# The order and pace of weight and activation loads at the start of an expert stage

**Profiler page.** One profiled execution on the slowest core, in us unless ns is written; L12 is line 12 of the kernel. 1 busy time (PEld: TensorE's weight loads), 2 busy tenths in 40 slices (PEclk: granted clock), 3 DMA queues, 4 the chain that ended last, 5 costly groups with the idle time before them and its releaser, 6 DMA issues. The chain is left out here.

```text
span 893.7 us, 15160 instructions
## 1 busy us (share of the span) xinstructions
PE 789.7 (88%) x5521; PEld 713.2 (80%) x5521; DVE 578.7 (65%) x1334; ACT 409.9 (46%) x740; POOL 159.4 (18%) x161
## 2 busy tenths in 40 slices
PE   7669999999999899999999988986179979999698
PEld 7558888898898888888888887875179979999564
DVE  3677858868868767867867875645035535544487
ACT  3573464464465365465464554423044435444111
POOL 0304003023023022122122130013000000000374
PEclk9969999999999899999999999997589989999889
DMA  7549103413413303313313216207826552111155
GB/s 276 172 160 321 36 25 106 143 48 106 142 48 107 134 32 130 107 59 129 108 59 121 105 48 261 94 36 291 321 83 213 199 169 91 48 47 47 44 175 171
DMA packets 51167, 111.97 MB, mean 125 GB/s; under 512 B 5641, under 2 KB 25498, under 8 KB 48290
## 3 DMA queue, kind: packets, MB, share of 16 engines
q1 hardware_dynamic: 40010, 80.47, 25.9%
q0 software_dynamic: 5376, 25.17, 7.8%
q10 hardware_dynamic: 5720, 5.51, 1.8%
HBM read 61.33 MB, written 49.81 MB: 124 GB/s over the span
## 5 line engine op out<-in xcount | busy, mean ns | idle before, releaser
L944 PE MATMUL ps_pv<-v_rows,att 128*128 128x96 f32 x1024 | 136.5, 279 | 8.8 <-ACT att L526 8.2
L944 PEld LDWEIGHTS ps_pv<-v_rows,att 128*128 128x128 f32 x1024 | 128.5, 197 | 13.0 <-ACT att L526 7.4
L706 DVE TENSOR_REDUCE rowmax<-ps_s 128x2 f32<-128x512 f32 x128 | 87.9, 688 | 36.9 <-PE ps_s L900 36.9
L526 ACT ACTIVATE att<-ps_a 128x512 f32<-128x512 f32 x128 | 75.3, 593 | 56.3 <-PE ps_a L925 56.1
L833 PE MATMUL ps_mm<-early,xt_or_ght 128*128 128x512 f32 x180 | 82.6, 459 | 15.5 <-DVE xt_or_ght L640 11.5
L1300 DVE CAST hid_hi<-hid_f 128x256 fp32r<-128x256 f32 x118 | 34.8, 295 | 94.9 <-ACT hid_f L1236 94.3
L446 POOL TENSOR_TENSOR sq<-qkraw 128x512 f32<-128x512 f32 x32 | 34.9, 1090 | 299.0 <-ACT qkraw L504 298.9
L835 PE MATMUL ps_mm<-early,xt_or_ght 128*128 128x512 f32 x180 | 72.9, 405 | 0.0
L834 PE MATMUL ps_mm<-early,xt_or_ght 128*128 128x512 f32 x180 | 72.8, 405 | 0.0
L168 POOL DMA_INDIRECT slots_scratch<-gh_tok,slot_idx x32 | 36.9, 1154 | 160.0 <-DVE slot_idx L160 150.8
L925 PE MATMUL ps_a<-stacks 100*128 100x256 f32 x256 | 58.6, 311 | 1.7 <-DVE stacks L767 1.1
(11 more groups left out here) (293 smaller groups left out, 2077.2 us busy)
## 6 DMA issues: line engine op xcount, KB each, us to landing
split_scratch<-half_split SPq DMA_DIRECT2D x44, 512.0 KB, 2.9
half_src<-in_e_w SPq DMA_DIRECT2D x40, 256.0 KB, 3.4
ring_late<-split_scratch POOLq DMA_DIRECT2D x8, 1024.0 KB, 10.3
early<-split_scratch POOLq DMA_DIRECT2D x7, 1024.0 KB, 5.8
y_scratch<-gh_tok SPq DMA_DIRECT2D x1, 6400.0 KB, 22.9
early<-split_scratch SPq DMA_DIRECT2D x6, 1024.0 KB, 12.8
gh_tok<-slots_scratch SPq DMA_DIRECT2D x21, 256.0 KB, 2.7
y_scratch<-y_slots ACTq DMA_DIRECT2D x21, 256.0 KB, 2.1
```

Source lines behind the costliest of these rows:

```text
L526: act.activation(att[:, h % 4, :], b_a[h % 2][:], ACT.Exp).then_inc(a_exp, 1)
L706: dve.tensor_reduce(rowmax[:, (h // HG) % 2, :, h % HG], b_s[h % 2][:].rearrange("p (t k) -> p t k", t=TB), AX.X, ALU.max).then_inc(v_max, 1)
L944: mm = pe.matmul(b_pv[:, o:o + PVW], att[:, h % 4, k * SEQ + t * P:k * SEQ + (t + 1) * P], v_rows[:, k, h * VW:h * VW + PVW], start=k == 0 ...
```

**Timings so far.**

| what | value |
|---|---|
| profiled execution, time | 895.48 us |
| its span in the trace | 893.7 us |
| TensorE matmuls (PE) busy | 789.7 us, 88% of the span |
| VectorE busy | 578.7 us, 65% |
| ScalarE busy | 409.9 us, 46% |
| GpSimd busy | 159.4 us, 18% |
| data moved | 111.97 MB, mean 125 GB/s |
| load of half an activation pair (512 KB), median from issue to landing, 605 to 740 us | 4.4 us into `ght_late`, 8.7 us into `xt_or_ght` |
| load of a tile's slots (256 KB), median from issue to landing | 2.7 us |
| PE busy from 608 to 625 us | 10.58 of 17.00 us, granted clock 0.80, 320 GB/s |
| PE busy from 644 to 661 us | 16.18 of 17.00 us, granted clock 0.83, 61 GB/s |
| PE busy from 726 to 837 us | 111.00 of 111.00 us, granted clock 0.97, 52 GB/s |

**Task.**

```python
h = x @ down_w + down_b                      # 512 -> 256
logits = x @ router_w + router_b - COST_LAMBDA * cost
probs = softmax(logits); topv, topi = top_k(probs, 2); gate = softmax(topv)
out = 0
for k in range(2):
    mask = one_hot(topi[..., k], 8)
    acc = 0
    for e, (w1, b1, w2, b2) in enumerate(expert_params):   # hidden sizes 256, 512, 768, 1024, twice
        hm = h * mask[..., e:e + 1]
        acc = acc + (gelu(gelu(hm) @ w1 + b1) @ w2 + b2)
    out = out + acc * gate[..., k:k + 1]
out = out + 0.1 * (gelu(gelu(h) @ shared_w1 + shared_b1) @ shared_w2 + shared_b2)
out = out @ up_w + up_b + gelu(x) @ core_w + core_b
```

**Patch.** The sync queue issues the third activation pair, with its wait for four hidden halves, ahead of the padding rather than behind it. The GpSimd queue no longer issues weight blocks 6 to 11 and the up projection's weights in one go after the last scatter: blocks 6 to 9 go out one at a time, each when one more unit of the shared expert has had its hidden layer (units 3, 4, 5 and 6); blocks 10 and 11 go out behind block 5, when the shared expert is done; and the up projection's weights go out with two experts done.

```diff
             @block.sync
             def _(sp):
                 load_gh(sp, ght_buf[1], 1)
+                sp.wait_ge(e_h, QB * HB)
+                load_gh(sp, ght_buf[0], 2)
                 sp.wait_ge(d_slots, 16 * 2 * NT)
                 sp.wait_ge(v_rows, 1)
                 sp.wait_ge(pk.sem, P_ZERO)
                 for e in range(E):
                     r = sp.value_load(route_i[0:1, 1, e:e + 1], min_val=e * REGION, max_val=(e + 1) * REGION - ST)
                     sp.dma_start(rows(slots_dram, r), y_slots[:]).then_inc(d_pad, 16)
-                sp.wait_ge(e_h, QB * HB)
-                load_gh(sp, ght_buf[0], 2)
                 first = []
                 first_tiles(sp, first, E)
                 sp.wait_ge(e_h, 2 * QB * HB)
...
                 scatter(pool, NB - 1)
-                load_blocks(pool, EARLY, RING)
-                pool.dma_start(w_up_t[:].bitcast(F32), split_dram[:, NHALF - LC:NHALF, :, :]).then_inc(d_up, 16)
+                for u in (4, 5, 6, 7):
+                    pool.wait_ge(e_h, u * HB)
+                    load_blocks(pool, EARLY + u - 4, EARLY + u - 3)
                 pool.wait_ge(e_y, Y0)
                 load_blocks(pool, EARLY - 1, EARLY)
+                load_blocks(pool, EARLY + 4, RING)
                 for e in range(1, E):
+                    if e == 3:
+                        pool.dma_start(w_up_t[:].bitcast(F32), split_dram[:, NHALF - LC:NHALF, :, :]).then_inc(d_up, 16)
                     k0, k1 = RING + B0[e - 1], min(RING + B0[e], NEB)
                     if k0 < k1:
                         pool.wait_ge(a_expert, e)
```

**Effect.** The edit saved 0.51% of the run time.

The changed kernel took 884.13 us (median of 20 runs, 880.33 to 896.2) against 889.07 us before (median of 20 runs, 883.79 to 894.83). The ratio is 0.9949 with a 95% interval of 0.9925 to 0.9972: faster by about half a per cent, some 5 us, where 16 were forecast.

A forecast was written before the change was run, and what follows sets the result against it. TensorE was taken as the bottleneck between 607 and 670 us, standing still 23.0 us for the third pair. A gain of 18 us, plus 2 for the clock, minus 4 for the burst, made 16 us: 872 us, from 866 to 880.

The forecast's parts named there:

- The wait for the third pair would go: Before the padding: third pair issued at about 610 us, landing near 615, ahead of TensorE's need at 620.6; 23.0 us wait goes.
- the 4.4 taken: Load of the third activation pair: 4.4 us a load, from issue at about 610 to landing near 615 us.
- The fourth pair would cost about 5 us: Behind the padding: pair issued near 624.5, landing at 629 to 633, wanted at about 627; TensorE waits some 5 us.
- The burst of three blocks would cost 4 us: At the shared expert's end: two more blocks load with block 5 beside expert 0's slots; 6 us of transfers, charged 4.
- The clock would give 2 us: TensorE around the third pair's wait: perhaps 2 us more gain because the clock falls for less time.
- The strongest way to the other side: Padding still takes 15 us, fourth pair takes the whole wait, burst holds up two slot loads 6 us each: about 895 us.

**Why the prediction was wrong.**

The forecast was 16 us less, 872 us; about 5 were measured (ratio 0.9949, 0.9925 to 0.9972), and 6.3 in the second block of one profile of each kernel. The main cause is that the 23.0 us wait for the third activation pair was replaced by a 12.4 us wait for the fourth, where 5 were forecast, and that waits for a tile's slots grew by 5.2 us: 23.0 - 12.4 - 5.2 leaves 5.4. The fourth pair came late mostly because the sync queue reads registers for 6.3 us before it issues that pair, which the forecast left out. Of the 9.7 us between 16 and 6.3, 7.4 lie in the fourth pair, 1.2 in the slots and 1.1 in the clock.

**The wait for the third pair would go.** Right. Its load is issued at 606.80 us and its halves land in 4.7 us (median), near the 4.4 taken, and TensorE waits for it no more.

**The fourth pair would cost about 5 us.** Wrong; this is the step that failed. The forecast took 8 us for the eight padding stores, starting as before, and issued the pair right behind them. The stores took 8.57 us, so that estimate was good. So was the time at which TensorE would want the pair: 627 us, less the 2.85 by which the second block begins earlier in the trace after, is 624.2, and 623.4 was measured. But the pair was issued at 630.09 us, where the forecast in the same count is 624.5 - 2.85 = 621.7, and it landed at 635.8. Of these 8.4 us, 6.3 are a term that the forecast put at nothing: behind the stores the sync queue reads eight values into registers before the pair's load, and the forecast left these reads out. Another 1.5 came because the last scatter, which the padding waits for, took 5.72 us to land in place of 4.16. The forecast put no price on loading the third pair beside that scatter; with the third pair left behind the padding and the weights paced all the same, the scatter took 2.54 us.

When the pair's load was put ahead of the padding and the reads, its wait fell to 0.9 us, so the place in the queue made it late. With the place as in the change but no weight block issued before expert 0 was done, 8.4 of the 12.4 us remained: most of the wait is the queue's work, the rest goes with the weights. No run moved the reads alone; their 6.3 us are read from the trace.

**The burst of three blocks would cost 4 us.** Nearly right. The slot load beside it took 10.21 us in place of 5.46, and its wait 7.3 in place of 2.6. With two of the three blocks moved to a later point the load took 5.82 us and the wait was 3.0.

**The clock would give 2 us.** Too much: TensorE's busy time in the second block fell by 0.9 us, from 240.99 to 240.07. The granted clock was 0.65 in the stretch in which it stands still after the change, 0.50 in that of before. No run isolates the clock, and the busy time of the same work varies by more than this between kernels (236.6 to 242.2 us).

**The strongest way to the other side**, about 895 us, had the fourth pair taking over the whole wait because the padding still takes 15 us, and two slot loads held up by 6 us each. The pair did take over the wait, but half of it, and with the padding issued in 8.57 us; one slot load took 4.8 us longer.

**What the forecast did not ask** is where the time goes once the pairs no longer wait. With both pairs ahead of the padding, the pairs cost 0.9 us in place of 12.4, yet the second block was only 1.1 us shorter, since TensorE then waited 17.3 us for the first tile's slots. Those need all the padding in place, and its last store took 17.95 us to land beside seven weight blocks. When besides no block was issued before expert 0 was done, the padding landed in 2.6 us (median), that wait was 5.0 us, and the kernel took 874.71 us (0.9857, 0.9811 to 0.9904). So the stage is held by two things one behind the other: the sync queue's work in sequence, and seven megabytes of weights that share the transfer engines with padding and activations. The change paces seven megabytes (block 5 among them in place of the up projection's weights), but by TensorE's own progress: when TensorE no longer stopped for a pair, the seven were issued within 18 us (614 to 632) in place of 31 (616.6 to 647.2).

The two parts of the change overlap: moving the third pair alone made the second block 5.9 us shorter, pacing the weights alone 6.9, both together 6.3.

**What to carry to other kernels.**

Before a wait is booked as gain, follow the queue that ended it through to the next thing TensorE needs, and count everything in that queue's program, register reads included: here the wait moved from the third pair to the fourth and, when that too was moved up, to the first tile. When several waits are served by the same transfer engines, count the bytes that must have moved by the time of each need, and move out of the window those that nobody needs there: reordering the third pair alone gained 0.6%, putting both pairs first and the seven megabytes later 1.4%. A pace set by the waiting engine's progress is no cap, since it speeds up with the engine.

**What the runs showed of the hardware.**

- A slot load of 256 KB waits for the blocks issued just before it on the other queue. Issued with none beside it, it landed in 2.67 us; about 1 us behind one block of 1 MB in 5.46 (kernel before) and 5.82 us (the changed kernel with two blocks of its burst moved later); behind two blocks in 8.12 (kernel before) and 8.55 us (changed kernel); behind three in 10.21 (changed kernel) and 10.48 us (weights paced, order as before). That is 2.5 to 3.2 us for each megabyte. The Trainium skill says (DMA: Bandwidth & Descriptors, "Issuing engines are not separate DMA queues") that transfers started by different engines run on the same 16 DMA engines and interleave. The traces agree: padding from the sync queue landed in 2.6 us (median) with no weights beside it and 11.8 us beside weights from GpSimd.
- The sync queue's own work can be as long as the transfers it starts. A padding store with its register read took about 1.2 us of the queue (615.14, 616.32, 617.46 us in the chain of waits of the changed kernel) and landed in 2.6 us (median) when no weights moved beside it; a register read by itself came about every 0.6 us, the last ones every 1.0 us. So eight stores and eight more reads kept the queue busy from 614.2 to 630.1 us. The read instruction took 266 ns at least and 283 ns in the median, and a bounds computation of 147 ns and an assertion followed. The Trainium skill gives a floor of about 600 ns for such a load (DMA: Bandwidth & Descriptors, "Latency and other measured facts"); the measured instruction is shorter, and the trace decides.
- An issue can itself be held: beside seven megabytes of weights one padding issue took 5.82 us in the kernel before, against a median of 0.376 us.
